# Four layers of attention and experts: context split beside the first normalisation, third layer's context normalised by GpSimd, first cross-attention's items later

## The chip, the cores and the metric

One Trainium2 chip; the program runs on one of its cores. The metric is the device time of one execution in microseconds, as a median of runs. Engines: TensorE (PE; its weight loads are PEld), VectorE (DVE), ScalarE (ACT), GpSimd (POOL), and SyncE (SP), which issues all DMAs here.

## The reference, cut to what matters

`x` is [4, 256, 128], the context `ctx_512` is [4, 1601, 64]. Eight sublayers add to `x` in turn:

```python
x = x + L0_xattn(layernorm(x), ctx)   # y = (causal self + cross(q from x, k and v from ctx)) @ Wp + bp, 16 heads of 8
x = x + L0_ffn(layernorm(x))          # 8 experts, gated silu, weights from a top-2 router
x = x + L1_xattn(layernorm(x), ctx)   # cross-attention, one head of 128
x = x + L1_ffn(layernorm(x))          # 8 experts, top 2
x = x + L2_xattn(layernorm(x), ctx)   # self block, then cross block; the cross block uses
                                      # yn = (ctx - mean(ctx)) * rsqrt(var(ctx) + 1e-5) * lny_g + lny_b  (over the 64 channels)
x = x + L2_ffn(...); x = x + L3_xattn(..., ctx); x = x + L3_ffn(...)
```

The mean and variance of a context token depend on the input alone, so the third layer's context (L2, "third layer" below) can be normalised at any time.

## The kernel before, in words

The program is a row of stages. `stage` opens a block in which each engine has its own instruction list; all engines meet at its end, SyncE too. What is issued between two stages (the loads of `Early.load`, on SyncE) stands in SyncE's list ahead of its part of the next stage, so the next barrier waits until SyncE has issued it, not until it has landed; `Early.ready` waits for the landing of all early loads so far.

Start. Five small early loads, then a stage that loads `x` and makes the identity, then `load_context` (a GpSimd memset and twelve loads of the context with tokens on partitions, `raw` [128, 4, 13, 64]), seventeen weight loads, the first layernorm (`layernorm` L122 to L181, then `transpose_tokens`), then `split_context`. The matmuls take fp32 as a rounded high part (fp32r) and a low part, x - high. `split_context` transposes the context by TensorE in 16 units, ScalarE writes the high part twice (`hi_lo`, `hi_one`), VectorE the low part; the tokens' high part is GpSimd's and their low part VectorE's. Three stores a batch go to DRAM (`Context`: `hi_lo` [4, 128, 1602], `hi_one` [4, 65, 1602] with a row of ones, `tok` [4, 128, 13, 192]), with two buffers for four batches, and the stage waits for all stores. Later stages load these.

First layer. `self_heads` ("l0self") needs no context. `cross_units` ("l0cross") runs 16 units (4 batches x 4 groups of heads) of 26 ticks. Per tick TensorE does one transposed score matmul of the current unit (L922, three banks, waits for the exponential two ticks back), one or two score matmuls for the maxima of the next unit (L931, three banks, each waits for the VectorE reduction L1006 three before it), then the items of a list `misc` in their order, all through one bank `p_x`: Q and four K projections of the unit three ahead (ticks +0, +3, ... +12), Z (sums to all rows, +14), M (negated maxima, turned and folded into Q by ScalarE in four copies L984, +17), V projections of the next batch (+20). Each item waits (`misc_free`) until the item before it was taken out of the bank, mostly by ScalarE at its next tick. Twice a unit TensorE does a block of value matmuls (L908). GpSimd turns the projected Q and K into three-part operands (L839 to L850: a masked high part KT, then the difference), in unit order; VectorE also copies the sums and makes a reciprocal (L1024) after Z.

Then the output projection, the norm, the router and `experts` ("l0experts"): SyncE loads expert weights into two slots in a loop, TensorE, ScalarE and VectorE work, GpSimd has nothing.

Third layer. After its self block: loads of the cross weights, `load_context` again (a stage, then twelve loads), `add_tokens`, two layernorms, a transpose, then `layernorm` over the 52 context tiles (L147 to L172) and `split_context` into a second `Context`, then `cross_context` ("l2cross").

```python
for s in Signals.sems:            # at each stage's beginning, on SyncE
    nc.sync.sem_clear(s)
with nc.Block() as block:         # all engines meet at its end
```

## Time and profile before

| | |
|---|---|
| median of three runs | 2618.2 us (2615.36 to 2618.87) |
| profiled execution, own time | 2625.43 us |
| span of its profile | 2623.7 us |
| mean granted TensorE clock | 0.879 of full speed |
| instructions | 36651 |
| DMA | 83.55 MB in 54336 packets |

The span is what the trace shows from the first to the last instruction; all times in rows are counted from its start. Rows of the order of time give start, duration, engine, line, operation, output<-input, and in brackets how long the engine was idle before and what ended that. A row with a count is a run of equal instructions, its duration from the first's start to the last's end.

### The profile page before, as it was taken

The page shows a single profiled execution, that of the slowest core. Times are in us where ns is not written, and L with a number is a line of the kernel's source. Part 1 is how long each engine was busy: PE and PEld are TensorE (multiplying, and loading weights), DVE is VectorE, ACT ScalarE, POOL GpSimd, SP SyncE. Part 2 cuts the span into 40 slices and gives each one's busy share as a digit, 9 for nine tenths or more (in the row PEclk, how much of TensorE's full clock was granted, in tenths as well). Part 3 has the DMA queues.
Part 4 walks back from the last instruction along what each step waited for, and adds up shares of the span by engine and source line. Part 5 has one row for each costly group of instructions (what it writes and reads, how often), then busy time and mean ns, then how long its engine had stood idle before and what let it go on. Part 6 is the DMA issues. An engine that isn't in the chain of part 4 may idle for free. (4 is left out here: it accounts for less than half of the span.)

```text
span 2623.7 us, 36651 instructions
## 1 busy us (share of the span) xinstructions
PE 2089.5 (80%) x12644; PEld 1415.5 (54%) x12644; DVE 1469.3 (56%) x3375; ACT 1215.0 (46%) x2558; POOL 1230.6 (47%) x639
## 2 busy tenths in 40 slices
PE   1778999998777747615999999945699999999957
PEld 1555666664446425503777777633565555555436
DVE  2675777672445359474666666513456565656332
ACT  2553777774225127312666666612245454545412
POOL 1526555530004000000799999950047777777820
PEclk7886999998788669856999999976789999999978
DMA  6000000000113035015000000001400100000010
GB/s 207 1 26 13 1 14 1 1 1 7 30 64 111 8 77 131 15 41 189 1 1 20 20 1 1 1 14 33 110 0 1 26 1 13 13 1 0 1 65 9
DMA packets 54336, 83.55 MB, mean 32 GB/s; under 512 B 30348, under 2 KB 38428, under 8 KB 52464
## 3 DMA queue, kind: packets, MB, share of 16 engines
q1 hardware_dynamic: 54160, 81.30, 10.7%
q8 instruction: 99, 1.62, 0.3%
q14 instruction: 77, 0.63, 0.1%
HBM read 48.05 MB, written 20.64 MB: 26 GB/s over the span
## 5 line engine op out<-in xcount | busy, mean ns | idle before, releaser
L1183 POOL TENSOR_TENSOR l3cross_acc<-l3cross_PT,l3cross_acc 128x1024 f32<-128x1024 f32 (+1 forms) x176 | 417.8, 2374 | 78.4 <-ACT l3cross_PT L1348 55.1
L1183 POOL TENSOR_TENSOR l2cross_acc<-l2cross_PT,l2cross_acc 128x1024 f32<-128x1024 f32 (+1 forms) x176 | 419.5, 2384 | 25.5 <-POOL l2cross_acc L1183 0.4
L1399 DVE TENSOR_REDUCE l3cross_mx<-bank 128x1 f32<-128x400 f32 (+1 forms) x512 | 263.4, 562 | 139.9 <-PE bank L1278 134.0
L1348 ACT ACTIVATE l3cross_PT<-bank 128x512 f32<-128x512 f32 (+1 forms) x416 | 244.9, 599 | 195.2 <-PE bank L1268 184.5
L1006 DVE TENSOR_REDUCE l0cross_mx<-bank 128x1 f32<-128x400 f32 (+1 forms) x512 | 258.8, 565 | 127.4 <-PE bank L931 126.8
L1399 DVE TENSOR_REDUCE l2cross_mx<-bank 128x1 f32<-128x400 f32 (+1 forms) x512 | 267.1, 566 | 95.0 <-PE bank L1278 88.1
L1348 ACT ACTIVATE l2cross_PT<-bank 128x512 f32<-128x512 f32 (+1 forms) x416 | 245.9, 599 | 116.8 <-PE bank L1268 107.8
L974 ACT ACTIVATE l0cross_PT<-bank 128x512 f32<-128x512 f32 (+1 forms) x416 | 228.6, 605 | 109.6 <-PE bank L922 109.2
L1250 PE MATMUL bank<-l3cross_PT,l3cross_raw 128*64 128x512 f32 (+1 forms) x832 | 200.1, 634 | 0.7 <-ACT l3cross_PT L1348 0.7
L931 PE MATMUL bank<-l0cross_K,l0cross_Q 128*128 128x400 f32 (+1 forms) x512 | 184.0, 393 | 9.5 <-POOL l0cross_K L850 8.9
L1278 PE MATMUL bank<-l3cross_hi_lo,l3cross_Qh 128*128 128x400 f32 (+1 forms) x512 | 180.3, 390 | 12.4 <-DVE l3cross_mx L1399 10.9
L1278 PE MATMUL bank<-l2cross_hi_lo,l2cross_Qh 128*128 128x400 f32 (+1 forms) x512 | 171.5, 369 | 15.1 <-DVE l2cross_mx L1399 13.6
L922 PE MATMUL bank<-l0cross_Q,l0cross_K 128*128 128x512 f32 (+1 forms) x416 | 176.4, 428 | 3.8 <-ACT l0cross_PT L974 3.6
L1265 PE MATMUL bank<-l2cross_Qh,l2cross_hi_lo 128*128 128x512 f32 (+1 forms) x416 | 172.9, 416 | 0.0
L1265 PE MATMUL bank<-l3cross_Qh,l3cross_hi_lo 128*128 128x512 f32 (+1 forms) x416 | 172.2, 414 | 0.0
L1268 PE MATMUL bank<-l3cross_Ql,l3cross_hi_one 65*128 65x512 f32 (+1 forms) x416 | 166.5, 400 | 0.0
L1268 PE MATMUL bank<-l2cross_Ql,l2cross_hi_one 65*128 65x512 f32 (+1 forms) x416 | 166.3, 400 | 0.0
L1278 PEld LDWEIGHTS bank<-l3cross_hi_lo,l3cross_Qh 128*128 128x128 f32 x512 | 101.9, 200 | 63.3 <-DVE l3cross_mx L1399 40.1
L211 PE MATMUL bank<-ident,xn 128*128 128x128 f32 x88 | 21.3, 424 | 140.6 <-PEq L60 140.6
L1278 PEld LDWEIGHTS bank<-l2cross_hi_lo,l2cross_Qh 128*128 128x128 f32 x512 | 98.8, 194 | 56.8 <-issue 19.3
L1250 PEld LDWEIGHTS bank<-l3cross_PT,l3cross_raw 128*64 128x64 f32 (+1 forms) x832 | 60.2, 146 | 124.7 <-issue 117.8
L931 PEld LDWEIGHTS bank<-l0cross_K,l0cross_Q 128*128 128x128 f32 x512 | 101.8, 199 | 47.1 <-DVE l0cross_mx L1006 31.7
(541 smaller groups left out, 4093.1 us busy)
## 6 DMA issues: line engine op xcount, KB each, us to landing
ctx_tok<-split_tok SPq DMA_DIRECT2D x4, 1248.0 KB
l1cross_tok<-ctx_tok SPq DMA_DIRECT2D x4, 1248.0 KB
ctx_tok<-l2split_tok SPq DMA_DIRECT2D x4, 1248.0 KB
l2self_Q<-l2self_HIQ SPq DMA_DIRECT2D x32, 128.0 KB, 2.5
l2self_K<-l2self_HIK SPq DMA_DIRECT2D x32, 128.0 KB, 2.5
ctx_hi_lo<-split_hi_lo SPq DMA_DIRECT2D x4, 801.0 KB
l0cross_hi_lo<-ctx_hi_lo SPq DMA_DIRECT2D x4, 801.0 KB, 4.3
l1cross_hi_lo<-ctx_hi_lo SPq DMA_DIRECT2D x4, 801.0 KB
```

Source lines behind the costliest of these rows:

```text
L211: mm = nc.tensor.transpose(g.bank[i % 4][:, n * P:(n + 1) * P], src[:, half * 4 + n, c * P:(c + 1) * P], g.ident[:])
L922: nc.tensor.matmul(p_st[n % 3][0:r, :], Kst[f % 4][:, t * P:t * P + r], Qz[f % 4][:, 2 * hp:2 * hp + 2, :].rearrange("p h q -> p (h q)"), ...
L931: nc.tensor.matmul(p_s[s_at % 3][:, 0:CW[c]], Qz[u % 4][:, j, a * P:(a + 1) * P], Kst[u % 4][:, C0[c]:C0[c] + CW[c]], start=True, stop=Tru ...
L974: nc.scalar.activation(PT[0:r, tile % NP, 2 * hp:2 * hp + 2, :].rearrange("p h q -> p (h q)"), p_st[n % 3][0:r, :], ACT.Exp, scale=scale). ...
L1006: nc.vector.tensor_reduce(mx[u % 2][:, j, a, c:c + 1], p_s[s_at % 3][:, 0:CW[c]], AX.X, ALU.max).then_inc(max_done, 1)
L1183: nc.gpsimd.tensor_tensor(o[0:r, :, :], x, y, ALU.add).then_inc(added, 1)
L1250: mm = nc.tensor.matmul(p_z[r_out, :], v, PT[0:r, (u * CT + t) % NP, heads, :], start=(t == 0), stop=(t == CT - 1), skip_group_check=True)
L1265: nc.tensor.matmul(p_st[n % 3][0:r, :], hi_lo[b % 2][:, t * P:t * P + r], Qh[f % 3][:, 2 * hp:2 * hp + 2, :].rearrange("p h q -> p (h q)") ...
L1268: nc.tensor.matmul(p_st[n % 3][0:r, :], hi_one[b % 2][:, t * P:t * P + r], Ql[f % 3][:, 2 * hp:2 * hp + 2, :].rearrange("p h q -> p (h q)" ...
L1278: nc.tensor.matmul(p_s[s_at % 3][:, 0:CW[c]], Qh[u % 3][:, j, a * P:(a + 1) * P], hi_lo[u // NG % 2][:, C0[c]:C0[c] + CW[c]], start=True, ...
L1348: nc.scalar.activation(PT[0:r, tile % NP, 2 * hp:2 * hp + 2, :].rearrange("p h q -> p (h q)"), p_st[n % 3][0:r, :], ACT.Exp, scale=scale). ...
L1399: nc.vector.tensor_reduce(mx[u % 2][:, j, a, c:c + 1], p_s[s_at % 3][:, 0:CW[c]], AX.X, ALU.max).then_inc(max_done, 1)
```

## The change

1. Start. `x` is the first load. The separate start stage, `load_context` and `split_context` go. The host passes the context in two further layouts, transposed (`ctxT`, doubled to 128 rows) and by tokens (`ctx_rows`). One stage, `first_norm`, makes the identity, the first normalisation and both splits. ScalarE writes the high parts, VectorE the low part of the transposed context, GpSimd the low part of the tokens; `hi_one` is stored from the same buffer, its row of ones once. Every batch has its own buffers. The end of the stores is waited for at the end of `self_heads`.
2. First cross-attention. The first unit's K is split by VectorE. `Moments`: after the maxima of each of the first thirteen units VectorE takes bn_stats and bn_aggr of four of the 52 context tiles; at the end a square root, a reciprocal, a transpose, a copy and one store of means and reciprocal deviations to DRAM (`ctx_stat`). Z, M and V stand at +15, +18, +23.
3. `ContextNorm`. Ahead of the second sublayer's norm nine loads: gain and shift as columns, the transposed context, and the means and deviations repeated over 128 partitions. In `experts` GpSimd makes of them, per batch, five operations over 1602 columns; SyncE stores `hi_one` and `hi_lo` of the second `Context` after the last expert weights.
4. Third layer. `load_context`, the context's layernorm and `split_context` go.

```diff
-def split_context(nc, name, g, ctx, raw):
...
+def first_norm(nc, name, g, x, xn, xnT, ctxT, tok_in, hi_lo, tok, one, ctx, stored):
...
             @block.sync
             def _(sp):
+                sp.wait_ge(set_, 1)
+                sp.dma_start(ctx.hi_one[:, CC, :], one[:]).then_inc(stored, 16)
                 for b in range(B):
+                    sp.wait_ge(hi_done, b + 1)
+                    sp.dma_start(ctx.hi_one[b, 0:CC, :], hi_lo[b][0:CC, :].bitcast(F32)).then_inc(stored, 16)
+                    sp.wait_ge(lo_done, b + 1)
+                    sp.dma_start(ctx.hi_lo[b, :, :], hi_lo[b][:].bitcast(F32)).then_inc(stored, 16)
+                for b in range(B):
                     sp.wait_ge(tok_lo, 2 * b + 2)
+                    sp.dma_start(ctx.tok[b, :, :, :], tok[b][:].bitcast(F32)).then_inc(stored, 16)
+
+            @block.gpsimd
+            def _(pool):
...
+                for b in range(B):
+                    pool.wait_ge(tok_hi, b + 1)
+                    for dst, src in ((slice(KA, 2 * CC), slice(0, CC - 1)), (slice(KV - 1, KV), slice(CC - 1, CC))):
+                        nc.gpsimd.tensor_tensor(tok[b][:, :, dst], tok_in[:, b, :, src], tok[b][:, :, src].bitcast(F32),
+                                                ALU.subtract).then_inc(tok_lo, 1)
...
             @block.scalar
             def _(act):
+                act.wait_ge(moments, 1)
+                nc.scalar.activation(std[:], rstd[:], ACT.Sqrt).then_inc(std_done, 1)
                 for b in range(B):
+                    g.ctx_in[b].ready(act)
+                    nc.scalar.copy(hi_lo[b][0:CC, :], ctxT[0:CC, b, :]).then_inc(hi_done, 1)
+                g.tok_in.ready(act)
+                for b in range(B):
+                    nc.scalar.copy(tok[b][:, :, 0:CC], tok_in[:, b, :, :]).then_inc(tok_hi, 1)
...
+                for half in range(2):
+                    dve.wait_ge(turned, half + 1)
+                    nc.vector.tensor_copy(xnT[:, 0, half * 512:half * 512 + 512], g.bank[half][:]).then_inc(kept, 1)
+                for b in range(B):
+                    dve.wait_ge(hi_done, b + 1)
+                    nc.vector.tensor_tensor(hi_lo[b][CC:2 * CC, :], ctxT[0:CC, b, :], hi_lo[b][0:CC, :].bitcast(F32),
+                                            ALU.subtract).then_inc(lo_done, 1)
...
+class Moments:
...
+    def take(self, k, sem):
+
+        raw = self.raw.rearrange("p b t c -> p (b t) c")
+        for n in range(k * self.ROUND, min((k + 1) * self.ROUND, B * CT)):
+            r = self.tile(n)
+            self.nc.vector.bn_stats(self.stats[0:r, n, :], raw[0:r, n, :]).then_inc(sem, 1)
...
+class ContextNorm:
...
+        for b in range(B):
+            if b == 0:
+                g.ctx_in[b].load(self.cols[:], cols)
+            g.ctx_in[b].load(self.n[b][:], src[b])
+            m = moments.rearrange("k b (o t) -> b o k t", o=1)[b]
+            g.ctx_in[b].load(self.mr[b][:], m.to_broadcast([P, 2, CT * P]))
+
+    def sync(self, sp, normed, stored):
+
+        sp.wait_ge(normed, 1)
+        sp.dma_start(self.ctx.hi_one[:, CC, :], self.one[:]).then_inc(stored, 16)
+        for b in range(B):
+            sp.wait_ge(normed, 1 + 5 * (b + 1))
+            sp.dma_start(self.ctx.hi_one[b, 0:CC, :], self.hi_lo[b][0:CC, :].bitcast(F32)).then_inc(stored, 16)
+            sp.dma_start(self.ctx.hi_lo[b, :, :], self.hi_lo[b][:].bitcast(F32)).then_inc(stored, 16)
+        sp.wait_ge(stored, 16 * (1 + 2 * B))
+
+    def gpsimd(self, pool, normed):
+
+        nc = self.nc
+        nc.gpsimd.memset(self.one[:], 1.0).then_inc(normed, 1)
+        pool.wait_ge(normed, 1)
+        for b in range(B):
+            n, hl, at = self.n[b], self.hi_lo[b], 1 + 5 * b
+            self.g.ctx_in[b].ready(pool)
+            nc.gpsimd.tensor_tensor(n[:], n[:], self.mr[b][:, 0, 0:TCE], ALU.subtract).then_inc(normed, 1)
+            pool.wait_ge(normed, at + 1)
+            nc.gpsimd.tensor_tensor(n[:], n[:], self.mr[b][:, 1, 0:TCE], ALU.mult).then_inc(normed, 1)
+            pool.wait_ge(normed, at + 2)
+            nc.gpsimd.tensor_scalar(n[:], n[:], self.cols[:, 0:1], self.cols[:, 1:2], ALU.mult, ALU.add).then_inc(normed, 1)
+            pool.wait_ge(normed, at + 3)
+            nc.gpsimd.tensor_copy(hl[:], n[:]).then_inc(normed, 1)
+            pool.wait_ge(normed, at + 4)
+            nc.gpsimd.tensor_tensor(hl[CC:P, :], n[CC:P, :], hl[CC:P, :].bitcast(F32), ALU.subtract).then_inc(normed, 1)
+            pool.wait_ge(normed, at + 5)
...
         if f >= 1:
-            misc.append((at + 14, "Z", f - 1, 0))
+            misc.append((at + 15, "Z", f - 1, 0))
         if f + 1 < U:
-            misc.append((at + 17, "M", f + 1, 0))
+            misc.append((at + 18, "M", f + 1, 0))
         if f < U and f // NG + 1 < B:
-            misc.append((at + 20, "V", f // NG + 1, f % NG))
+            misc.append((at + 23, "V", f // NG + 1, f % NG))
...
+                    if u == 0:
+                        continue
...
+                dve.wait_ge(evac_done, by_act[1 + len(CW)])
+                dve.wait_ge(q_done, 4)
+                nc.vector.tensor_scalar(KT[:], KF[:, T:T + TCE], mask[:, 1:2], None, ALU.mult).then_inc(first_turn, 1)
+                dve.wait_ge(first_turn, 1)
+                nc.vector.tensor_tensor(Kst[0][:], KF[:, T:T + TCE], KT[:].bitcast(F32), ALU.subtract).then_inc(k_done, 1)
...
+                            if u < ROUNDS:
+                                moments.take(u, measured)
+                                dve.wait_ge(measured, 1 + 2 * moments.ROUND * u + moments.ROUND)
+                                moments.join(u, measured)
...
         def l0_ffn():
+            nc.sync.wait_ge(moments_stored, 16)
+            with Space(nc, "l2ctx") as s:
+                beside = ContextNorm(nc, g, s, g.ctx2, a["ctxT"], stat, a["l2ctx_gb"])
+                normed("l0f")
...
-                    raw = s1("raw", [P, B, CT, CC])
-                    load_context(nc, "l2load", g, raw, a["ctx_512"])
...
-                    layernorm(nc, "l2ctx_ln", flat, flat, a["L2_xattn_a2_lny_g"], a["L2_xattn_a2_lny_b"], width=CC, groups=B,
-                              last=LAST + 1, early=g.early)
-                    split_context(nc, "l2split", g, ctx2, raw)
```

## Rows read from the trace of the kernel before

**Rows 1.** The page, part 1: busy us (share of the span) and instructions.

```profile
PE 2089.5 (80%) x12644; PEld 1415.5 (54%) x12644; DVE 1469.3 (56%) x3375; ACT 1215.0 (46%) x2558; POOL 1230.6 (47%) x639
```

**Rows 2.** Order of time, the first 66 us.

```profile
8.41 1.65 DVE L147 BATCH_NORM_STATS2 l0a_ln_stats<-x 128x6 f32<-128x128 f32 x8 [8.41 <-PEq L60]
...
11.46 2.14 DVE L162 TENSOR_SCALAR xn<-x,l0a_ln_mv,l0a_ln_rstd 128x128 f32<-128x128 f32 x8
...
65.22 0.27 DVE L1677 MEMSET bank<- 128x256 f32 x1 [12.43 <-PEq L60]
```

**Rows 3.** DMA issues of x: count, KB, median us to landing.

```profile
x<-in_x SPq DMA_DIRECT2D x1, 512.0 KB, 4.0
```

**Rows 4.** Windows: length, busy of each engine, PEclk, DMA share, GB/s.

```profile
8.40:26.50 18.10, 1.94 (x8) 1.57 (x8) 5.49 (x27) 2.06 (x3) 0.01 (x1) 1.00 0.74 164
31.50:64.50 33.00, 6.03 (x31) 3.61 (x31) 11.45 (x20) 8.88 (x23) 3.47 (x4) 0.57 0.83 305
285.00:310.00 25.00, 23.35 (x188) 15.85 (x184) 18.03 (x36) 18.00 (x36) 13.36 (x10) 1.00 0.01 1
777.50:788.00 10.50, 1.68 (x6) 0.80 (x6) 1.24 (x4) 0.94 (x2) 0.65 (x3) 0.50 0.90 308
```

**Rows 5.** Order of time around the first K of the cross-attention.

```profile
197.55 0.59 ACT L954 ACTIVATE l0cross_KF<-bank,l0a_l0cross_bk 128x400 f32<-128x400 f32 x1 [1.13 <-PE bank L877]
198.24 4.34 POOL L848 TENSOR_SCALAR l0cross_KT<-l0cross_KF,l0a_l0cross_mask 128x1602 fp32r<-128x1602 f32 x1 [2.63 <-ACT l0cross_KF L954]
...
206.37 5.97 PE L931 MATMUL bank<-l0cross_K,l0cross_Q 128*128 128x402 f32 x12 [8.86 <-POOL l0cross_K L850]
```

**Rows 6.** Waits between 260 and 580: us in total, times, longest.

```profile
DVE l0cross_mx L1006 <- PE bank L931: 86.4, 51, 2.8
...
PE bank L884 <- ACT l0cross_Q L984: 13.0, 12, 1.1
...
PE bank L895 <- ACT l0cross_KF L954: 6.9, 12, 0.6
```

**Rows 7.** Order of time in the third layer.

```profile
1125.61 1.65 DVE L147 BATCH_NORM_STATS2 l_ln_stats<-l2a_r 128x6 f32<-128x128 f32 x8 [8.21 <-PEq L60]
...
1143.36 6.68 DVE L147 BATCH_NORM_STATS2 l2ctx_ln_stats<-l2context_raw 128x6 f32<-128x64 f32 x52 [0.32 <-PEq L60]
...
1213.15 1.94 PE L1193 MATMUL bank<-l2a_l2cross_wqk 32*128 32x64 f32 x8 [19.56 <-PEq L60]
```

**Rows 8.** VectorE groups (xcount, busy us, mean ns, idle before); the latter two from 1114 to 1213.

```profile
L172 DVE TENSOR_TENSOR l2context_raw<-l2context_raw,l2ctx_ln_gb 128x3072 f32<-128x3072 f32 x2 | 6.7, 3359 | 0.1
...
L147 DVE BATCH_NORM_STATS2 l2ctx_ln_stats<-l2context_raw 128x6 f32<-128x64 f32 (+1 forms) x52 | 6.7, 206 | 0.3 <-PEq L60 0.3
...
L151 DVE BATCH_NORM_AGGREGATE l2ctx_ln_mv<-l2ctx_ln_stats 128x2 f32<-128x6 f32 (+1 forms) x52 | 3.5, 145 | 0.0
```

**Rows 9.** Groups on GpSimd by form, the whole span.

```profile
L850 POOL TENSOR_TENSOR l0cross_K<-l0cross_KF,l0cross_KT 128x1602 fp32r<-128x1602 f32 x16 | 57.7, 3609 | 1.3
...
L341 POOL CAST split_tok<-context_raw 128x832 fp32r<-128x832 f32 x4 | 3.5, 881 | 13.8 <-DMA ctx_tok<-split_tok 13.7
```

**Rows 10.** Line 355: VectorE's token split; duration in ns min/median/max.

```profile
L355 DVE TENSOR_TENSOR l2split_tok<-l2context_raw,l2split_tok x8: 169/594/1655, 1180.4 to 1200.5; 128x819 fp32r<-128x819 f32 x4, 128x13 fp32r<-128x13 f32 x4
```

**Rows 11.** Order of time in a unit of the cross-attention.

```profile
307.75 0.58 DVE L1006 TENSOR_REDUCE l0cross_mx<-bank 128x1 f32<-128x402 f32 x1 [0.93 <-PE bank L931]
...
308.24 1.75 DVE L1024 RECIPROCAL l0cross_rz<-bank 128x256 f32<-128x256 f32 x1
```

**Rows 12.** Order of time from the norm to the end of the experts.

```profile
654.73 1.65 DVE L147 BATCH_NORM_STATS2 l0f_ln_stats<-x 128x6 f32<-128x128 f32 x8 [0.54 <-DVE x L1814]
...
677.18 0.35 SPq L1878 DMA_DIRECT2D l0experts_w<-in_l_w  x1
...
746.70 0.33 SPq L1879 DMA_DIRECT2D l0experts_w<-in_l_w  x1
...
767.27 1.13 DVE L1962 SCALAR_TENSOR_TENSOR x<-bank,wts,x 128x128 f32<-128x128 f32 x4 [0.59 <-PE bank L1906]
```

More of the change, by code:

```diff
@@ L272, in split_context @@
[L272 to L291 removed]
+        self.tok = nc.dram_tensor(name + "_tok", [B, P, CT, KV], F32).ap() if tok else None
@@ L306, in _ @@
             @block.tensor
             def _(pe):
[L308 to L316 removed]
+                pe.wait_ge(made, 2)
@@ L317, in _ @@
+                for half in range(2):
+                    for n in range(4):
+                        t = half * 4 + n
+                        pe.wait_ge(step, 2 * NT + 1 + t + 1)
+                        mm = nc.tensor.transpose(g.bank[half][:, n * P:(n + 1) * P], xn[:, t, :], g.ident[:])
                     mm.then_inc(turned, 1)
@@ new lines, in _ @@
+                for n in range(NT):
+                    nc.vector.bn_stats(stats[:, n, :], x[:, n, :]).then_inc(step, 1)
+                dve.wait_ge(step, NT)
+                for n in range(NT):
+                    nc.vector.bn_aggr(mv[:, n, :], stats[:, n, :]).then_inc(step, 1)
+                dve.wait_ge(step, 2 * NT)
+                nc.vector.tensor_scalar(rstd[:], mv[:, :, 1], EPS, None, ALU.add).then_inc(moments, 1)
+                dve.wait_ge(std_done, 1)
+                nc.vector.reciprocal(rstd[:], std[:]).then_inc(step, 1)
@@ L734, in cross_units @@
     wq, wk, wv, bq, bk, bv, mask, sel = w
+    ROUNDS = -(-B * CT // Moments.ROUND)
     def keys(t):
@@ L939, in _ @@
                         values(*block_at[tick])
+                pe.wait_ge(max_done, U * NS)
+                pe.wait_ge(spread, 4)
+                nc.tensor.transpose(p_s[0][0:2 * B * CT, 0:P], moments.out[:].rearrange("p k n -> p (k n)"), g.ident[:]).then_inc(spread, 1)
             @block.scalar
@@ L985, in _ @@
                         m_at += 1
+                act.wait_ge(spread, 2)
+                nc.scalar.activation(moments.std[:], moments.out[:, 1, :], ACT.Sqrt).then_inc(spread, 1)
             @block.vector
```

232 lines of the change are left out of this document (113 added, 119 removed).

## The prediction

> **What bounds the kernel now.** I read the page first: TensorE is busy 80% of the span and no other engine above 56% [rows 1], but that is a mean over many stages that run one after another, each closed by a barrier of all engines. So the question is not which engine is full, but which stages shrink. The views that answer it are the order of time at the places that the diff touches, and the waits inside the first cross-attention.
>
> Start. The first normalisation starts at 8.41, after `x` has landed (4.0 us from its issue), and is done at 13.60 [rows 2, 3]. From 31.5 to 64.5 DMA moves 305 GB/s [rows 4] while the engines mostly idle: `split_context` is bound by its 9.8 MB of stores (four batches of 0.82, 0.42 and 1.28 MB). Self-attention starts at 65.22 [rows 2].
>
> First cross-attention. GpSimd's two operations on the first K stand alone between ScalarE's last copy (ends 198.14) and the first score matmul at 206.37 [rows 5]. Later, in a unit of 25 us, TensorE shows 23.4 us busy, VectorE and ScalarE 18.0 each [rows 4]: the three are near their limits in turn. TensorE's gaps are two waits: 13.0 us in 12 times before V (for ScalarE's fold of the maxima) and 6.9 us in 12 before Z (for ScalarE's K copy) [rows 6].
>
> Third layer. The normalisation at 1125.61 starts 8.21 us after VectorE was free: the barrier waits for SyncE, which issues twelve context loads first. From 1143.36 to 1213.15 the chip does nothing but normalise, split and store the context [rows 7].
>
> **The first stage.** `x` is now issued first, at 0.8, and lands 4.0 us later [rows 3]; I add 1 us for the context loads right behind it: 5.8. The norm chain took 5.2 us (8.41 to 13.60) [rows 2]: 11.0, xnT soon after. Then VectorE makes four low parts, 64x1602 each. Its tensor_tensor of 3072 columns took 3.36 us [rows 8], 1.09 ns a column, so 1.75 us each: done about 19.5. GpSimd is later: x, ctxT, the self weights and `ctx_rows` are 4.5 MB, at 305 GB/s [rows 4] some 15 us, landing at 17. ScalarE's first cast of tokens some 0.9 (GpSimd's took 0.88 [rows 9]), then GpSimd's four low parts of 819 columns: 3.61 us for 1602 [rows 9] is 2.2 ns a column, 2.15 us each with the one-column piece, so 26.5. Issue of the last store and barrier 1.3: self-attention at 27.8 instead of 65.2, **-37.4**.
> The 9.8 MB of stores don't go away, but SyncE waits for them only at the end of self-attention. That has no DMA of its own and goes on for over 100 us (the K copies of the stage behind it come at 197.55 [rows 5]), against 32 us of stores. If that cover were gone they'd cost those 32. The weights that self-attention needs are issued ahead of the stores and are down before 27.8.
> Bounds: at the 164 GB/s of the start before [rows 4] the tokens land at 30 and the gain is 24; if nothing queues behind VectorE's chain it is 41. I keep 30 to 41 as likely, since the 164 was for rows of 256 bytes with gaps of issue, and these rows are of 6 to 13 KB.
> VectorE's token split before took 0.17, 0.59 and 1.65 us (min, median, max) [rows 10]; the slow one ran while GpSimd cast the next batch. The Trainium skill (SBUF — State Buffer, Who interferes with whom) says that a VectorE operation with two SBUF inputs and a GpSimd operation that reads SBUF lock each other out for a whole instruction. By it VectorE's low parts and GpSimd's first pieces would add up to 2 us here, inside the bound above, and 2502 would be the sum; VectorE's operations beside GpSimd in the expert stage read one input from PSUM and would be free.
>
> **First K.** GpSimd's 4.34 and 3.61 us [rows 5, 9] become two VectorE operations on 1602 columns: 1.75 for the one with two inputs by the row above; for the one with a single input no row of such a length stands, so I let it be from half of that to all of it, 2.6 to 3.6 together with gaps against 8.1: **-4.8** (-5.5 to -4.3). VectorE is idle there; behind it waits only the moments' memset, covered by three free score banks.
>
> **Moments and later items.** 52 bn_stats took 6.7 us, 52 aggregates 3.5 [rows 8], 10.2; with thirteen waits 12.8 us on VectorE, 1.0 a unit, behind each unit's last maximum. What is queued behind them is the score reductions, and TensorE waits for those once three banks are full. In that place VectorE has, per unit, a gap of 0.93 us ahead of its third reduction and then a reciprocal of 1.75 us beside TensorE's values block [rows 11], so most of the 1.0 is covered; I charge a third, +4. Z one tick later and V three leave ScalarE three ticks behind K and five behind M: both waits of TensorE can go, 19.9 us at most [rows 6]. But ScalarE and VectorE have only 7 us of 25 free [rows 4], partly under the values blocks, so I give half back, -10. Together **-6**; bounds -20 (all returned, nothing exposed) and +13 (nothing returned, all exposed).
> The tail adds a square root, a reciprocal, a transpose, a copy and a store. Behind ScalarE's root nothing is queued. VectorE waits for it ahead of the last Z reciprocal, 1.75 us [rows 11]; TensorE's transpose runs beside that, the copy and store beside GpSimd's last scaling: **+0.3** (0 to 2).
>
> **Expert stage.** Nine loads, 10.1 MB (4 x 0.82, and 4 x 1.70 for the moments repeated over 128 partitions), are issued from about 654.5, ahead of the norm, the router and the weights of 677.18 [rows 12]. At 305 GB/s [rows 4] they last to 688, so the first weights land at 688 instead of 680: **+8**. If the weights pass them: 0; at 240 GB/s, +18. SyncE's nine issues at 0.5 us end at 659, in time for the norm's barrier; at 1.2 us each they'd add 5. The Trainium skill (DMA: Bandwidth & Descriptors, Queues, rings and completion order) says that each DMA engine takes its descriptors in ring order, so the weights can't overtake. By it +8 holds and 0 is out; the trace agrees in the window from 777.5 [rows 4]: of twelve loads the first batch's 2.5 MB were there at its end, when 3.2 MB had moved.
> GpSimd, idle there before, does a memset of 1.4 us and four times 3.6 + 3.6 + 4.34 + 1.7 + 3.6 + 0.5 of waits = 17.3 [rows 5, 9]: 71 us from 676.5, so done at 748, before the stage's last weights. Nobody on the chip waits for it but SyncE, and its nine stores (4.9 MB) stand behind the last weights anyway, issued at 746.70, now 755. They need 16 + 2 us: 773, against an end of 768.4 + 8 [rows 12]. Hidden by 3 us; each microsecond beyond that counts in full.
>
> **Third layer.** Without the loads the norm starts at 1116.8, not 1125.6: -8.8. Without context norm and split, the cross-attention starts right behind 1143.04, not at 1213.1: -69.8 [rows 7]. Together **-78.6** (2 us either way); no other work stands in these stretches, and what replaces it has been charged above.
>
> **Sum.** -37.4 - 4.8 - 6 + 0.3 + 8 - 78.6 = -118.5. The profiled execution (2625.4, its span 2623.7) would become 2507; it lies 7.2 above the median of the runs, 2618.2, and that becomes 2499.7, say **2500**.
>
> **Rivals.**
> 1. VectorE becomes the bound of the thirteen units: the moments show in full and the later items return nothing, +13 instead of -6: 2519. For it, 18.0 busy of 25; against it, VectorE waited 86 us for TensorE's scores between 260 and 580 [rows 6].
> 2. Tokens land late in the first stage (24 to 30 saved, not 37): 2507 to 2513. For it, the 164 GB/s [rows 4]; against it, the longer rows.
> 3. The cross-attention gets back all its waits: 2486. For it, the two waits are all of TensorE's gaps; against, the other two engines' load.
> 4. GpSimd becomes the bound of the expert stage. At twice its times, 142 us and 18 of stores, the stage would end 61 us later than counted: 2561. Against: sixteen of its tensor_tensors average 3609 ns beside a VectorE busy 18 us of 25 [rows 4, 9].
> 5. Slower than before: the loads of repeated moments crawl, and the expert weights wait behind them. To eat 118 us the 10.1 MB must last 150 us, under 67 GB/s. Every loaded window shows 164 or more [rows 4].
> 6. This edit does not do what it looks like: the weights find no backlog. Then +8 is gone: 2492, inside the range.
>
> **Chances.** The forecast, with rival 6 in its own range (2488 to 2512), 0.54; rival 1 0.15; rival 2 0.12; rival 3 0.08; rival 4 0.08; rival 5 0.03. All bounds added up give 2472 and 2541; without rivals 4 and 5 and the joint extremes that is 2482 to 2526. Faster by over 0.2% (5 us, about what a measurement of this kernel can tell) 0.97; rival 5 divides into within 0.01 and slower 0.02.
>
> **What would show it.** Right: self-attention's first VectorE operation near 28; the first score matmul 3 to 4 us behind the last K copy; no wait of TensorE before V and Z; 33 us, not 25.6, from the norm to the first expert matmul; GpSimd done before the experts; the third layer's cross-attention right behind its transposes. Wrong: GpSimd or the stores ending the expert stage, units longer than 25 us, or tokens landing past 20. The likeliest to fail are the length of the backlog and the thirteen units, where three engines share the limit.

## Result

Median 2506.4 us over four runs (2504.2 to 2509.3) against 2618.5 before: ratio 0.9575, 95% interval 0.9558 to 0.9591, 112.1 us less. Forecast were 2500 and -118.5, range 2482 to 2526. Run again beside the experiments the changed kernel took 2506.1 (2500.3 to 2507.8).

The page of the changed kernel, part 1, which answers to [rows 1]:

```profile
PE 2056.9 (82%) x12541; PEld 1399.2 (56%) x12541; DVE 1437.1 (57%) x3279; ACT 1199.7 (48%) x2500; POOL 1275.6 (51%) x653
```

The two profiled executions differ by 121.2 us, not by 112. By stretches, each from the order of time (start of the stretch's first work to the next one's):

| stretch | before | after | change | forecast |
|---|---|---|---|---|
| span's start to self-attention | 65.2 | 39.4 | -25.8 | -37.4 |
| to the first score matmul | 141.2 | 136.6 | -4.6 | -4.8 |
| to the norm of the second sublayer | 448.4 | 441.1 | -7.2 | -5.7 |
| to the next norm (experts inside) | 114.0 | 117.0 | +3.0 | +8 |
| to the third layer's add | 347.4 | 343.3 | -4.1 | 0 |
| to the third layer's cross-attention | 97.1 | 19.5 | -77.6 | -78.6 |
| to the end | 1410.4 | 1405.5 | -4.9 | 0 |

The fifth and the last row hold work that the change does not touch, but for 1.2 us: the stage that cleared the last context tile ahead of the add is gone, and VectorE waits 0.52 instead of 1.69 us there. The rest goes with the granted clock where it was looked at; that it is only the clock wasn't shown. In the stretch with the second layer's experts (from 869.7 before, 836.8 after) it was 0.73 before and 0.87 after, and that stretch 49.3 and 41.9 us long; its main part, from the first expert matmul to the next norm, lasted 42.2 and 34.8 us. Of the experiments, which leave it alone, two have 42 us as well and the others 34 to 38. Leaving those out, the touched stretches sum to -25.8 - 4.6 - 7.2 + 3.0 - 1.2 - 77.6 = -113.4, and the medians say -112.1. The third row is uncertain by some 3 us: in a second profile of the changed kernel it is 438.0 instead of 441.1. Between the first two negated maxima, one row a unit (see "Units of the cross-attention"), the granted clock was 0.91 there and 0.79 here; in the fourteen units behind, at a clock of 1.00 in every profile, the two agree within 0.2 us.

**The start.** Order of time, which answers to [rows 2]. The tokens have landed when ScalarE casts them, at 20.2; the four token stores are one row of SyncE:

```profile
18.98 0.43 SPq L73 DMA_DIRECT2D l_br<-in_L_ffn_br  x1
...
20.23 3.24 ACT L315 CAST context_tok<-l0a_tok 128x832 fp32r<-128x832 f32 x4 [4.38 <-DMA l0a_tok<-in_ctx_rows]
...
21.27 8.32 POOL L293 TENSOR_TENSOR context_tok<-l0a_tok,context_tok 128x819 fp32r<-128x819 f32 x8 [15.25 <-ACT context_tok L315]
...
30.81 1.77 SPq L274 DMA_DIRECT2D ctx_hi_lo<-context_hi_lo  x1
32.62 6.27 SPq L277 DMA_DIRECT2D ctx_tok<-context_tok  x4
...
39.43 0.27 DVE L1773 MEMSET bank<- 128x256 f32 x1 [20.50 <-PEq L60]
```

ScalarE's casts and GpSimd's low parts are done at 29.6. Self-attention begins at 39.4, behind SyncE's last issue of a token store, which ends at 38.9. SyncE is busy with the issues of the loads until 19.4, so the first of its thirteen stores is issued at 19.5, though ScalarE's first high part was ready at 10.0. Line 272 holds the four stores of `hi_one`; durations in ns, min/median/max:

```profile
L272 SPq DMA_DIRECT2D ctx_hi_one<-context_hi_lo x4: 482/1928/2332, 19.9 to 28.4; - x4
```

**DMA.** Windows: length, busy of each engine, PEclk, DMA share, GB/s. They answer to [rows 4]. GB/s is what all DMA of the core moves, and the lines with "..." between them don't follow each other:

```profile
5.40:10.00 4.60, 1.05 (x5) 0.85 (x5) 4.20 (x24) 1.74 (x2) 0.62 (x1) 1.00 1.04 215
...
30.00:38.90 8.90, 0.00 (x0) 0.00 (x0) 0.00 (x0) 0.00 (x0) 0.00 (x0) 1.00 1.02 347
622.00:630.00 8.00, 5.49 (x24) 5.05 (x24) 1.91 (x13) 1.87 (x2) 0.00 (x0) 0.50 0.99 399
...
640.00:645.00 5.00, 0.00 (x0) 0.00 (x0) 0.00 (x0) 0.69 (x1) 4.84 (x3) 0.50 1.01 409
728.00:730.00 2.00, 2.00 (x14) 1.52 (x13) 1.03 (x2) 0.60 (x1) 0.00 (x0) 1.00 0.97 349
731.00:732.00 1.00, 1.00 (x11) 1.00 (x11) 1.00 (x4) 0.00 (x0) 0.00 (x0) 1.00 0.03 13
```

The loads of the start move 215 GB/s at first, 228 from 10 to 15 and 381 from 15 to 20.2; while nothing but stores is under way (30 to 38.9) it is 347; the nine loads behind the norm move 399 to 415.

**First K**, which answers to [rows 5]:

```profile
172.24 0.59 ACT L1026 ACTIVATE l0cross_KF<-bank,l0a_l0cross_bk 128x400 f32<-128x400 f32 x1 [1.12 <-PE bank L946]
172.93 1.05 DVE L1075 TENSOR_SCALAR l0cross_KT<-l0cross_KF,l0a_l0cross_mask 128x1602 fp32r<-128x1602 f32 x1 [10.91 <-ACT l0cross_KF L1026]
174.02 1.83 DVE L1077 TENSOR_TENSOR l0cross_K<-l0cross_KF,l0cross_KT 128x1602 fp32r<-128x1602 f32 x1
...
175.99 1.34 PE L1000 MATMUL bank<-l0cross_K,l0cross_Q 128*128 128x402 f32 x3 [3.79 <-DVE l0cross_K L1077]
```

From the last copy's end (172.83) to the matmul 3.16 us; 8.23 before.

**Units of the cross-attention.** Waits between 230 and 550 (us in total, times, longest), against [rows 6]:

```profile
DVE l0cross_mx L1087 <- PE bank L1000: 66.8, 51, 2.9
...
PE bank L991 <- ACT l0cross_PT L1046: 10.3, 14, 0.7
...
PE bank L964 <- ACT l0cross_KF L1026: 1.9, 12, 0.2
```

and the row of the negated maxima, one a unit: the first starts at 207.8, the last at 561.6, fifteen units in 353.7 us. Before it was 361.9:

```profile
L1093 DVE TENSOR_REDUCE l0cross_negm<-l0cross_mx x16: 187/189/193, 207.8 to 561.6; 128x8 fp32r<-128x32 f32 x16
```

```profile
L1012 DVE TENSOR_REDUCE l0cross_negm<-l0cross_mx x16: 187/188/189, 237.8 to 599.7; 128x8 fp32r<-128x32 f32 x16
```

TensorE's two waits before V and Z, 19.9 us in all, have become 1.9, and a new one stands beside them, 10.3 us for the exponential where there were 0.8. The balance, 8.5, is close to the 8.1 by which the fifteen units got shorter; the window is not exactly theirs.

**Experts.** Order of time from the norm to the next one, against [rows 12]:

```profile
617.12 1.65 DVE L147 BATCH_NORM_STATS2 l0f_ln_stats<-x 128x6 f32<-128x128 f32 x8 [0.53 <-PEq L60]
...
639.70 0.35 SPq L1979 DMA_DIRECT2D l0experts_w<-in_l_w  x1
...
646.28 2.07 PE L1998 MATMUL bank<-xnT,l0experts_w 128*128 128x512 f32 x2 [17.04 <-DMA l0experts_w<-in_l_w]
...
694.41 3.58 POOL L419 TENSOR_TENSOR l2ctx_hi_lo<-l2ctx_n,l2ctx_hi_lo 64x1602 fp32r<-64x1602 f32 x1
...
724.20 1.97 SPq L400 DMA_DIRECT2D ctx_hi_lo<-l2ctx_hi_lo  x1
...
732.70 1.13 DVE L2065 SCALAR_TENSOR_TENSOR x<-bank,wts,x 128x128 f32<-128x128 f32 x4 [0.59 <-PE bank L2009]
734.15 1.65 DVE L147 BATCH_NORM_STATS2 l1a_ln_stats<-x 128x6 f32<-128x128 f32 x8 [0.33 <-PEq L60]
```

First matmul 29.2 us behind the norm (25.6 before), GpSimd done at 698.0, the last of the nine stores issued at 726.2 and the DMA still by 731 (window 731 to 732: 13 GB/s); VectorE ends the stage at 733.8.

**Third layer**, against [rows 7]:

```profile
1077.45 1.23 DVE L1851 TENSOR_TENSOR l2a_r<-l2a_r,l2a_x 128x1024 f32<-128x1024 f32 x1 [0.52 <-PEq L60]
1079.19 1.64 DVE L147 BATCH_NORM_STATS2 l_ln_stats<-l2a_r 128x6 f32<-128x128 f32 x8 [0.52 <-PEq L60]
...
1096.97 0.27 DVE L1455 MEMSET bank<- 128x256 f32 x1 [0.41 <-PEq L60]
```

### The profile page after: what moved, and what is told of

Same layout as the page of the kernel before. It is cut to its first block and busy times, and to the rows that moved or that the text cites. A ratio compares the mean times of both kernels' runs of the same rounds, so it can differ in the third digit from the quotient of the medians.

```text
span 2502.5 us, 36153 instructions
## 1 busy us (share of the span) xinstructions
PE 2056.9 (82%) x12541; PEld 1399.2 (56%) x12541; DVE 1437.1 (57%) x3279; ACT 1199.7 (48%) x2500; POOL 1275.6 (51%) x653
## 3 DMA queue, kind: packets, MB, share of 16 engines
q1 hardware_dynamic: 42661, 86.33, 11.6%
q8 instruction: 98, 1.61, 0.3%
## 5 line engine op out<-in xcount | busy, mean ns | idle before, releaser
L1344 PE MATMUL bank<-l3cross_PT,l3cross_raw 128*64 128x512 f32 (+1 forms) x832 | 193.3, 616 | 0.7 <-ACT l3cross_PT L1442 0.7
L917 POOL TENSOR_SCALAR l0cross_KT<-l0cross_KF,l0a_l0cross_mask 128x1602 fp32r<-128x1602 f32 x15 | 65.1, 4340 | 88.4 <-ACT l0cross_KF L1026 88.4
```

What stands on the lines that cost most here:

```text
L917: nc.gpsimd.tensor_scalar(KT[:], KF[:, T:T + TCE], mask[:, 1:2], None, ALU.mult).then_inc(kq_turn, 1)
L1344: mm = nc.tensor.matmul(p_z[r_out, :], v, PT[0:r, (u * CT + t) % NP, heads, :], start=(t == 0), stop=(t == CT - 1), skip_group_check=True)
```

## Experiments

Each is the changed kernel with one edit, unless it says otherwise. Stretches are from its own profile.

**1. The stores of the first stage, issued later.**

```diff
-                sp.dma_start(ctx.hi_one[:, CC, :], one[:]).then_inc(stored, 16)
-                ... (the 13 stores in first_norm)
+                sp.wait_ge(lo_done, B)
+                sp.wait_ge(tok_lo, 2 * B)
...
                 if stored is not None:
+                    stores(sp)
                     sp.wait_ge(stored, 16 * (1 + 3 * B))
```

> All thirteen context stores are issued by SyncE in the self-attention's stage instead of in the first stage; nothing else changes. Theory (the first stage ends with SyncE's issues, the last at 38.9, long after GpSimd's last low part at 29.6): self-attention starts at 30.2 instead of 39.4, the 9.2 us stay, median 2506.4 - 9.2 = about 2497. Rival 1 (the stores' bytes bound it, they only come due somewhere else: the cross-attention's context loads or the end of self-attention wait for them): self-attention starts at 30 but the cross-attention's first score matmul stays at 176, median 2506. Rival 2 (the stage is not bound by SyncE at all): self-attention still at 39, median 2506.

Measured: 2498.1 (2484.7 to 2502.5, six runs), ratio to before 0.9522 (0.9494 to 0.9550). Self-attention starts at 29.9, the first score matmul at 166.9 instead of 176.0, and the issues are as slow as before, only nobody waits for them:

```profile
29.93 0.27 DVE L1766 MEMSET bank<- 128x256 f32 x1 [10.95 <-PEq L60]
...
35.26 2.57 SPq L2558 DMA_DIRECT2D ctx_hi_one<-context_hi_lo  x1
...
43.88 6.12 SPq L2561 DMA_DIRECT2D ctx_tok<-context_tok  x4
```

SyncE's issues ended the first stage; the bytes were hidden: from self-attention's start to the first score matmul it is 137.0 us, against 136.6. Both rivals fall. The median is 8.0 below the changed kernel's, where 9.2 was expected.

**2. The four token stores on ScalarE's queue.**

```diff
-                for b in range(B):
-                    sp.wait_ge(tok_lo, 2 * b + 2)
-                    sp.dma_start(ctx.tok[b, :, :, :], ...)
...
+                    act.wait_ge(tok_lo, 2 * b + 2)
+                    nc.scalar.dma_start(ctx.tok[b, :, :, :], ...)
```

> The four token stores (5 MB) are issued by ScalarE, whose own queue they then use; SyncE keeps the nine others. Theory 1 (an issue is slow because the queue that it goes to is full, each queue by itself): SyncE ends at 32.6, ScalarE soon after GpSimd's last low part, self-attention starts at 33, median 2500. Theory 2 (it is slow because the DMA engines behind all queues are full): the issues of both engines are slow, self-attention starts at 38 to 39, median 2506.

Measured: 2502.6 (2495.6 to 2504.1), ratio 0.9549 (0.9527 to 0.9571); self-attention at 31.5. The issues of both engines, in ns, and what the stage waited for last:

```profile
L315 ACTq DMA_DIRECT2D ctx_tok<-context_tok x4: 326/338/358, 23.3 to 29.5; - x4
...
L272 SPq DMA_DIRECT2D ctx_hi_one<-context_hi_lo x4: 487/1368/2382, 19.8 to 28.3; - x4
```

```profile
29.53 1.38 SPq L274 DMA_DIRECT2D ctx_hi_lo<-context_hi_lo  x1
...
31.45 0.27 DVE L1773 MEMSET bank<- 128x256 f32 x1 [12.24 <-PEq L60]
```

ScalarE's issues of 1.28 MB took 0.34 us each in the same microseconds in which SyncE's of 0.4 MB took up to 2.4, and from 23 to 30 the DMA moved 351 GB/s. So busy DMA engines don't make an issue slow by themselves: theory 2 falls, and theory 1 foresaw this. What in its own queue makes an issue slow is open. ScalarE issued only four, 2 us apart, and SyncE's first three stores were cheap too (0.4 to 0.6 us); and the bytes alone don't do it, since in the changed kernel SyncE issued the nine loads for GpSimd, 10.1 MB, from 617.1 to 621.8 in 0.33 to 0.66 us each. SyncE's last store was issued at 30.9, earlier than the 32.6 expected, and still ended the stage.

**3 to 5. The later items and the moments: each undone alone, then both.**

```diff
-            misc.append((at + 15, "Z", f - 1, 0))
+            misc.append((at + 14, "Z", f - 1, 0))
-            misc.append((at + 18, "M", f + 1, 0))
+            misc.append((at + 17, "M", f + 1, 0))
-            misc.append((at + 23, "V", ...))
+            misc.append((at + 20, "V", ...))
```

and, for the moments,

```diff
-                            if u < ROUNDS:
-                                moments.take(u, measured)
-                                dve.wait_ge(measured, 1 + 2 * moments.ROUND * u + moments.ROUND)
-                                moments.join(u, measured)
-                            elif u == ROUNDS:
-                                dve.wait_ge(measured, 1 + 2 * B * CT)
+                            if u == ROUNDS:
```

> The changed kernel with Z, M and V back at +14, +17, +20; the moments stay. What is read is the time from the first score matmul to the norm behind the cross-attention: 448.4 us in the kernel before, 441.1 in the changed one. Theory of the prediction (the later items return 10, the moments cost 4): 451, median about 2516. Rival (the later items return all 18 us of TensorE's two waits, and the moments cost 10): 459, median 2524. Rival (the moments are free and the later items return 7): 448, median 2514.

> The changed kernel without the 52 bn_stats and 52 bn_aggr of the context, so the third layer's context is normalised with means of zero and variances of zero (the computation is changed there, the instructions behind it are the same). Theory of the prediction (moments cost 4): 437 instead of 441 from the first score matmul to the norm, median about 2502. Rival (the moments are exposed in full): 428 to 431, median 2495. Rival (they are free): 441, median 2506.

> The changed kernel with the old places of Z, M and V and without the 52 bn_stats and 52 bn_aggr (means and variances of zero in the third layer's context normalisation). It closes the square of the two edits. If the two add: the same 448 us from the first score matmul to the norm as the kernel before, median about 2513. If they work on each other (the later items are what makes room for the moments): less than what the three other corners add up to.

The first and the last negated maximum in the three profiles (old places; no moments; neither):

```profile
L1093 DVE TENSOR_REDUCE l0cross_negm<-l0cross_mx x16: 187/189/190, 207.5 to 570.8; 128x8 fp32r<-128x32 f32 x16
```

```profile
L1093 DVE TENSOR_REDUCE l0cross_negm<-l0cross_mx x16: 187/189/190, 206.7 to 559.0; 128x8 fp32r<-128x32 f32 x16
```

```profile
L1093 DVE TENSOR_REDUCE l0cross_negm<-l0cross_mx x16: 187/189/190, 205.4 to 566.8; 128x8 fp32r<-128x32 f32 x16
```

The expectations name the time from the first score matmul to the norm: it is 450.0 with the old places (451 expected), 439.6 without the moments (437; 441 if they are free) and 444.6 with neither (448), against 441.1 and 438.0 in two profiles of the changed kernel. That stretch holds about 30 us ahead of the first negated maximum and the first unit, where the granted clock went from 0.50 to 1.00 at different moments: between the first two negated maxima it was 0.72 with the old places and without the moments and 0.91 with neither. Behind the second negated maximum it was 1.00 in all, and fourteen units can be compared:

| from the second to the last negated maximum, us | with moments | without |
|---|---|---|
| new places | 334.3 (334.1 when run again) | 332.9 |
| old places | 343.8 | 342.9 (the kernel before: 342.9) |

The profiles of the other experiments, all with new places and moments, have 334.0 to 334.3 there. So the later places return 10.0 without moments and 9.5 with them, and the moments cost 1.3 in the new places and 0.9 in the old: the two edits add within half a microsecond. A unit in the middle lasts 24.3 with moments and without; what they cost stands almost all between the second and the third negated maximum (24.3 against 23.4). The first unit, which these numbers leave out, took 19.5 with the old places and without the moments alike, at the same clock. The medians are 2512.8 (2507.8 to 2521.6) with the old places, 2506.6 (2502.1 to 2508.8) without the moments and 2512.8 (2511.7 to 2519.6, three runs; a fourth took 9856 us and is left out) with neither, against 2506.1: the same order, with 6 to 7 us for the later items. With the old places TensorE's waits are those of the kernel before:

```profile
PE bank L953 <- ACT l0cross_Q L1056: 12.9, 12, 1.1
...
PE bank L964 <- ACT l0cross_KF L1026: 6.9, 12, 0.6
...
PE bank L991 <- ACT l0cross_PT L1046: 0.8, 1, 0.8
```

So by the units it is about 10 that the later items return, as the prediction had it, and neither 18 nor 7, and the moments cost about 1 and not 4.

**6. The loads for GpSimd, divided.** SyncE's loop over the experts is written out for it.

```diff
-        for b in range(B): ... (nine loads ahead of the norm)
+        self.load(0)
+        self.load(1)
...
+                        if n == 1:      # behind the first two experts' weights
+                            beside.load(2)
+                            beside.load(3)
```

> Ahead of the norm only the first two batches' loads for GpSimd are issued (5 MB); the other two stand behind the first two experts' weights. Theory (the 3.6 us between norm and first expert matmul, 29.2 against 25.6, are the backlog of 10.1 MB at 400 GB/s): 5 MB are down 13 us after the norm, the first expert matmul comes 25.6 us after the norm, the stage loses nothing later, median 2503. Rival (the delay is something else, such as the nine issues or the barrier): still 29 us, median 2506. Rival (the later loads collide with the third expert's weights): first matmul at 25.6, the gain lost in the stage, median 2506.

Measured: 2502.0 (2494.7 to 2507.7), ratio 0.9543 (0.9519 to 0.9567). Norm, first expert matmul and GpSimd's last operation:

```profile
616.20 0.49 DVE L147 BATCH_NORM_STATS2 l0f_ln_stats<-x 128x6 f32<-128x128 f32 x2 [0.53 <-PEq L60]
...
641.62 1.22 PE L2011 MATMUL bank<-xnT,l0experts_w 128*128 128x512 f32 x1 [13.30 <-DMA l0experts_w<-in_l_w]
...
693.45 3.58 POOL L422 TENSOR_TENSOR l2ctx_hi_lo<-l2ctx_n,l2ctx_hi_lo 64x1602 fp32r<-64x1602 f32 x1
```

25.4 us from the norm to the first matmul instead of 29.2, and from there to the next norm 88.0 against 87.9. The 3.6 us were the backlog.

**7. GpSimd's scaling in four forms.**

```diff
+            if b == 0:
+                nc.gpsimd.tensor_scalar(n[:], n[:], self.cols[:, 0:1], self.cols[:, 1:2], ALU.mult, ALU.add).then_inc(normed, 1)
+            elif b == 1:
+                nc.gpsimd.tensor_scalar(n[:], n[:], self.cols[:, 0:1], None, ALU.mult).then_inc(normed, 1)
+            elif b == 2:
+                nc.gpsimd.tensor_scalar(hl[:], n[:], self.cols[:, 0:1], self.cols[:, 1:2], ALU.mult, ALU.add).then_inc(normed, 1)
+            else:
+                nc.gpsimd.tensor_scalar(hl[:], n[:], self.cols[:, 0:1], None, ALU.mult).then_inc(normed, 1)
```

> GpSimd's scaling of the context in four forms, one a batch: mult and add with float32 output as in the changed kernel; mult alone with float32 output; mult and add with rounded (fp32r) output; mult alone with fp32r output. Batch 1 leaves out the shift, batches 2 and 3 gain and shift, in the third layer's context normalisation. In the cross-attention mult alone with fp32r output takes 4.34 us, here mult and add with float32 output 1.69. If the output's type makes the price: 1.7, 1.7, 4.3, 4.3. If the single scalar operand makes it: 1.7, 4.3, 1.7, 4.3. If neither (VectorE and ScalarE beside it in the cross-attention make it): 1.7 four times.

```profile
L416 POOL TENSOR_SCALAR l2ctx_n<-l2ctx_n,l2ctx_cols x1: 1683/1683/1683, 647.2 to 647.2; 128x1602 f32<-128x1602 f32 x1
L418 POOL TENSOR_SCALAR l2ctx_n<-l2ctx_n,l2ctx_cols x1: 4348/4348/4348, 661.6 to 661.6; 128x1602 f32<-128x1602 f32 x1
L420 POOL TENSOR_SCALAR l2ctx_hi_lo<-l2ctx_n,l2ctx_cols x1: 1682/1682/1682, 678.6 to 678.6; 128x1602 fp32r<-128x1602 f32 x1
L422 POOL TENSOR_SCALAR l2ctx_hi_lo<-l2ctx_n,l2ctx_cols x1: 4351/4351/4351, 693.0 to 693.0; 128x1602 fp32r<-128x1602 f32 x1
```

The single operation is the slow one, whatever it writes: 4.35 against 1.68. Only the operations are compared; the program ran once (2514.8) and its time decides nothing.

**8. The same in the cross-attention.**

```diff
-  nc.gpsimd.tensor_scalar(KT[:], KF[:, T:T + TCE], mask[:, 1:2], None, ALU.mult)
+  nc.gpsimd.tensor_scalar(KT[:], KF[:, T:T + TCE], mask[:, 1:2], 0.0, ALU.mult, ALU.add)
```

> GpSimd's masked copies of Q and K in the cross-attention as mult and add of 0.0 instead of mult alone; nothing else. By the four forms of the run before, 4.34 becomes 1.68 us a unit, 40 us of GpSimd's busy time in all. Theory (GpSimd waits for ScalarE there, 83 and 45 us, and nobody waits for it): no change, 2506. Rival (ScalarE's next K copies wait for GpSimd): units shorter than 24.3 us, up to 10 us in all, 2496.

```profile
L917 POOL TENSOR_SCALAR l0cross_KT<-l0cross_KF,l0a_l0cross_mask x15: 1609/1612/1622, 191.8 to 515.7; 128x1602 fp32r<-128x1602 f32 x15
```

Measured: 2505.6 (2504.8 to 2508.0), ratio 0.9561 (0.9546 to 0.9576): 2.7 us less of GpSimd a unit, and no unit shorter (24.3). GpSimd bounds nothing there.

**9. The third layer's part undone.**

```diff
-                beside = ContextNorm(nc, g, s, g.ctx2, a["ctxT"], stat, a["l2ctx_gb"])
...
+                    load_context(nc, "l2load", g, raw, a["ctx_512"])
...
+                    layernorm(nc, "l2ctx_ln", flat, flat, ...)
+                    split_context(nc, "l2split", g, ctx2, raw)
```

> The third layer's part undone alone: its context is loaded, normalised, split and stored where it was in the kernel before, GpSimd does nothing in the first experts' stage and the nine loads are gone; the moments are still taken. Theory: the experts' backlog of 3.6 comes back, the 77.6 between the third layer's add and its cross-attention and 1.2 of the stage that clears the last tile are lost, median 2506.1 - 3.6 + 78.8 = about 2581. Rival (part of what the profile shows there is given back or paid elsewhere): more than 5 us away from it.

Measured: 2579.3 (2569.4 to 2583.9), ratio 0.9838 (0.9812 to 0.9863), 73.2 above the changed kernel against 75.2 expected, with medians that leave several us open. Norm to first expert matmul 25.7 again, VectorE's wait ahead of the add 1.71 again. The expected sum, and with it the largest term, holds within that scatter.

**10. A joined version.** Experiments 1 and 6 together, the tokens' load ahead of the self-attention weights, and the low parts of two batches' tokens on VectorE:

```diff
-                for b in range(B):      # GpSimd
+                for b in (0, 3):
...
+                for b in (1, 2):        # VectorE
+                    dve.wait_ge(tok_hi, b + 1)
+                    ... nc.vector.tensor_tensor(tok[b][:, :, dst], tok_in[:, b, :, src], tok[b][:, :, src]..., ALU.subtract)
```

> A version meant to beat both kernels: all context stores issued in the self-attention's stage; the tokens' load ahead of the self-attention weights; the low parts of the tokens of two batches taken by VectorE, of the other two by GpSimd; the loads for GpSimd's normalisation divided, two batches ahead of the norm, two behind the first two experts' weights. If each edit keeps what it gave or should give alone: tokens down at about 17, the four low parts at 22.5, self-attention at 23 instead of 39.3 (16 us), first expert matmul 25.5 instead of 29.2 us after the norm (3.6 us), median about 2486. Rival (VectorE's and GpSimd's operations on the tokens, both of two operands in SBUF, keep each other out, as the Trainium skill has it on the page SBUF — State Buffer, Who interferes with whom): the four low parts take as long one after another as they would alone, 2 x 0.9 + 2 x 2.1 = 6 us from about 17.5, self-attention at 25, median 2488. Rival (the stores, now 7 us earlier, meet nothing, but the weights behind the tokens are late for self-attention): self-attention at 26 or later, median 2490.

Measured: 2491.6 (2481.6 to 2492.9), ratio to before 0.9498 (0.9479 to 0.9517). The low parts of the tokens on GpSimd and VectorE, in ns, and self-attention's first operation:

```profile
L285 POOL TENSOR_TENSOR context_tok<-l0a_tok,context_tok x4: 227/1504/2768, 19.0 to 24.6; 128x819 fp32r<-128x819 f32 x2, 128x13 fp32r<-128x13 f32 x2
...
L336 DVE TENSOR_TENSOR context_tok<-l0a_tok,context_tok x4: 203/1446/2139, 19.7 to 22.8; 128x819 fp32r<-128x819 f32 x2, 128x13 fp32r<-128x13 f32 x2
...
25.48 0.27 DVE L1775 MEMSET bank<- 128x256 f32 x1 [0.77 <-PEq L60]
```

GpSimd's four took from 18.97 to 24.86, VectorE's from 19.71 to 24.71, near the 6 us that they need one after another: the first rival holds. VectorE's last one of 13 columns took 1.89 us (0.17 to 0.20 elsewhere) beside GpSimd's of 2.77, at a time, from 22, when the DMA moved 4 GB/s or less. Self-attention starts 13.7 us earlier than in the repeated run of the changed kernel (39.2), not 16, and the first expert matmul comes 25.2 us behind the norm. In the changed kernel, beside an idle VectorE, GpSimd's longest was 1.93 us, here 2.77.

**11. The joined version with all low parts on VectorE.**

```diff
-                for b in (0, 3): ... nc.gpsimd.tensor_tensor(...)
-                for b in (1, 2):
+                for b in range(B):
```

> The joined version, with all four low parts of the tokens on VectorE and none on GpSimd. In the joined version VectorE's two operations of 819 columns took up to 2.14 us and GpSimd's up to 2.77 while both ran, and the four were done 24.9. If the two engines keep each other out there, VectorE alone (0.9 us each by 1.09 ns a column) does each low part right behind ScalarE's cast of it, the last cast ends 21.2, so the low parts are done at 22.2 and self-attention starts at 22.8 instead of 25.5; median about 2489. Rival (the operations are slow because of the transfers into SBUF that run beside them): four operations of 2.1 us, 28, self-attention at 28.5 or later, median 2494.

```profile
L331 DVE TENSOR_TENSOR context_tok<-l0a_tok,context_tok x8: 173/590/1012, 19.0 to 23.0; 128x819 fp32r<-128x819 f32 x4, 128x13 fp32r<-128x13 f32 x4
...
23.84 0.27 DVE L1770 MEMSET bank<- 128x256 f32 x1 [0.66 <-DMA l_br<-in_L_ffn_br]
```

At most 1.01 us an operation with the same transfers beside it, all four done at 23.2, self-attention at 23.8 (22.8 expected), a microsecond later than expected because VectorE's last low part of the other layout ends at 19.0. It was the other engine, not the transfers. Median 2489.9 (2482.7 to 2496.0), ratio 0.9502 (0.9482 to 0.9522): as fast as experiment 10 within the scatter, and both faster than the changed kernel by about 15 us (2506.1 against 2491.6 and 2489.9).

## Why the prediction was right, and where its terms were off

The forecast of 2500 missed the median by 6.4 us, and part of that closeness is luck. Stretch by stretch the first stage gave 11.6 us less than forecast, and the expert stage cost 5.0 less, the cross-attention gave 1.5 more; the others differ by about 1. The errors of single terms are larger than that of their sum, 5.1.

**First stage, -37.4: the step that failed.** "Issue of the last store and barrier 1.3" was the mis-sized term. It counted one issue, but thirteen stand in SyncE's queue, and they take from 19.5 until 38.9 against 29.6 for the last engine: 9.3 us too little, and experiment 1 gives 9.5 back. Nor did it count that SyncE issues loads until 19.4. The prices were to be had: in the kernel before, SyncE's store of `hi_one` and that of the tokens took 1.2 to 1.5 us each from the second batch on, and only that of `hi_lo`, behind a wait, 0.3 (here the token stores, in ns). The prediction read only how fast the bytes went, though it weighed issues of 1.2 us in the expert stage, where they then took 0.33 to 0.66.

```profile
L302 SPq DMA_DIRECT2D ctx_tok<-split_tok x4: 319/1344/1512, 34.2 to 53.4; - x4
```

Its other error there, tokens down at 20.2 and not at 17, because the loads ran at 215 to 228 GB/s until 15 and not at 305, was rival 2's mechanism, and "tokens landing past 20" one of its signs of being wrong; it made GpSimd end at 29.6 and not 26.5, and was hidden under SyncE. The gain, 25.8, lies outside the 30 to 41 that were called likely. It lies inside the bound of 24, which had been drawn for that rival and not for what happened: that is luck.

**First K, -4.8:** measured -4.6; 1.05 and 1.83 us, with the gaps 3.16 of the 2.6 to 3.6 allowed (the lower end of the gain that goes with them is 4.5, not 4.3).

**Moments and later items, -6 (and +0.3 for the tail):** -7.2 together (-10.4 in the second profile), and experiments 3 to 5 part the two. The later items return about 10 (half of 19.9 was the guess, and the other half did turn into a wait for ScalarE). The moments cost about 1, not 4: this was the mis-sized term. Behind a unit's last maximum VectorE has more room than "a third exposed". The tail, from the last negated maximum to the norm, is 55.0 before and 55.5 after: +0.5 for +0.3, where the profiles with the new places and moments lie between 54.8 and 55.5. Rivals 1 (moments exposed in full) and 3 (all waits returned) both fall.

**Expert stage, +8:** +3.6 to the first matmul, -0.6 behind it. The mechanism was right (experiment 6), the rate not: 10.1 MB at 400 GB/s last 25 us from the issue, not 33 at 305. The rate of 305 came from stores. The loads in the window from 777.5 showed 308, but with the time of their first issues in it; from 779 to 788 they moved 352. Two thirds of the 10.1 MB are one row of 13 KB for each batch, repeated; whether that makes 400 of 352 wasn't tested. That each DMA engine takes the descriptors of a queue in ring order is what the Trainium skill says (DMA: Bandwidth & Descriptors, Queues, rings and completion order), and the trace agrees: weights issued at 639.7 wait until the loads ahead are through, the DMA falls from 409 GB/s to 34 at 646, and matmul starts at 646.3. At 240 GB/s the same sum gives +17, not +18. GpSimd needed 59 us and not 71: the scaling was taken at 4.34 us from the cross-attention's row, which is the slow form (experiment 7), and took 1.69. Rival 4 falls. The stores ended about 3 us ahead of the stage, as the sum had it.

**Third layer, -78.6:** -77.6, and 1.2 more ahead of it for a stage whose removal the prediction did not name. Its -8.8 for the loads can't be had in this stretch: the add ends at 1117.4 in the kernel before, so the norm could not start at 1116.8, and the wait fell from 8.21 to 0.52, 7.7. Experiment 9 finds 73 for the whole part by the medians, after the 3.6 that the backlog costs.

**The port.** The Trainium skill (SBUF — State Buffer, Who interferes with whom) has a VectorE operation with two SBUF inputs and a GpSimd operation that reads SBUF block each other, one instruction after another. The prediction weighed that at up to 2 us in the first stage. There the subtractions of the two engines never met: VectorE was done at 18.9, GpSimd began at 21.3. Where experiment 10 made them meet, the trace agrees with the rule: 5.9 us for 2.1 and 4.2 us of work.

The base was well chosen: the profiled execution before lay 7.2 above the median, that after 2.2 below, and the sum of the touched stretches (-113.4) agrees with the medians where the two spans (-121.2) do not, though with the second profile of the changed kernel it would be -116.5.

## What to carry to other kernels

Count every DMA issue of a moved or widened step by the duration that such issues had in the trace, not by the bytes alone, and look at when the issuing engine comes to it: here the stage ended with its slowest queue, and stores that nobody needs soon belong in the sync program of a stage that is long anyway. Loads placed ahead of a stage delay the next ones by their bytes over the rate; issue only what its reader needs first. An item moved later in an in-order schedule gives back its wait, but here only half of it came, since the next engine in turn became the one waited for.

## What the runs showed of the hardware

- An issue by SyncE took 0.4 to 0.6 us for the first three stores of the first stage and 1.2 to 2.3 for the next ten; in experiment 2 ScalarE's four took 0.34 in its own queue beside SyncE's of up to 2.4. Nine loads of 10.1 MB in SyncE's queue took 0.33 to 0.66 each. In the joined version a 64 KB load behind the tokens took 5.6 us to issue (0.43 in the changed kernel, where the tokens come after it).
- GpSimd's tensor_scalar of 1602 columns takes 4.35 us with one operation and 1.68 with two (mult and add), with float32 and with rounded output, and 1.61 where the second operation is an add of the constant 0.0.
- VectorE and GpSimd, each with two SBUF operands, kept each other out: 5.9 us for work that alone takes 2.1 (VectorE: half of the 4.14 of experiment 11) and 4.2 (GpSimd: half of the 8.32 of the changed kernel).
- The second layer's expert stage, with nothing changed in it, took 49.3 us at a granted clock of 0.73 in one profile and 41.9 at 0.87 in another.
